# Seventy-eight extra matrix products on TensorE between the first stages of a decoder layer

### Which function is being tuned?

```python
x = x + attn(layernorm(x))                    # attn: x + mamba2(layernorm(x)*ln_w + ln_b)
x = x + xattn(layernorm(x), ctx, adj, mask)   # softmax(QK/4 + adj, masked) V, 16 heads of 16
x = x + ffn(layernorm(x))                     # x @ W[tile_of_position] + b

# mamba2:
zxbcdt = u @ in_proj_w.T                      # -> z, xBC, dt
xBC = silu(causal_conv4(xBC) + conv_b)        # -> x, B, C
h = h * exp(dt * A) + dt * x * B ; y = h . C  # scan over the sequence, 8 heads
y = (y + D * x) * silu(z); y = y * rsqrt(mean(y * y) + eps) * norm_w
return y @ out_proj_w.T
```

### What was edited?

A table `WARM` names eight stages and a count for each. When TensorE comes to one of them in the first batch, it first issues that many products of the 128x128 matrix `ones` with itself, into the first 128 columns of bank `pt[1]`, which nothing reads. They stand ahead of the stage's own waits, and carry no semaphore. Before the first of them TensorE waits until VectorE has filled `ones`.

```diff
+WARM = {('lnT',): 20, ('bc', 4): 6, ('bc', 0): 8, ('cum',): 8, ('v', 0): 8, ('seg', 0, 0): 14, ('v', 1): 4, ('intra', 0): 10}
...
+                def warm(n):
+
+                    for _ in range(n):
+                        mm(pt[1][:, 0:P], ones[:, :], ones[:, :], True, True)
+
                 def m(stg, b):
                     k = stg[0]
+                    if b == 0 and k == "lnT":
+                        pe.wait_ge(setup["dve"], 2)
+                    if b == 0:
+                        warm(WARM.get(stg, 0))
                     if b == 0 and k == "lnT":
                         pe.wait_ge(ident_in, total(ident_in))
```

### What did one profiled run look like?

How to read it: one execution, slowest core, us unless ns; L and a number is a source line. 1 busy time by engine, 2 the same in 40 slices (tenths; PEclk the granted TensorE clock), 3 DMA queues, 4 the chain that set the end, 5 groups by cost and what they waited for, 6 DMA issues and landing times. The chain is left out here.

```text
span 1228.6 us, 29870 instructions
## 1 busy us (share of the span) xinstructions
PE 1125.7 (92%) x10292; PEld 834.4 (68%) x10292; DVE 986.3 (80%) x2518; ACT 811.5 (66%) x1500; POOL 610.0 (50%) x531
## 2 busy tenths in 40 slices
PE   4678999999999999999999999999999999987797
PEld 2346677777777677767767776767777777766554
DVE  5867887888879887888878787988878887868686
ACT  2324786668676777678667876677567867677532
POOL 4554467336833574545742672447442682330376
PEclk9789999999999999999999999999999999999999
DMA  7042105400432023400531033302440042152013
GB/s 213 1 120 78 53 7 145 125 27 27 122 90 92 27 71 97 132 6 28 155 117 31 27 101 100 103 16 68 107 119 29 27 106 70 59 168 90 14 34 138
DMA packets 101812, 96.52 MB, mean 79 GB/s; under 512 B 17342, under 2 KB 76993, under 8 KB 100897
## 3 DMA queue, kind: packets, MB, share of 16 engines
q1 hardware_dynamic: 92912, 76.42, 20.3%
q0 software_dynamic: 6528, 17.57, 6.4%
q10 hardware_dynamic: 2224, 0.62, 0.2%
HBM read 71.49 MB, written 27.26 MB: 80 GB/s over the span
## 5 line engine op out<-in xcount | busy, mean ns | idle before, releaser
L1010 ACT ACTIVATE T<-T,nmx 128x512 f32<-128x512 f32 x512 | 369.3, 724 | 181.2 <-DVE nmx L1414 178.4
L1414 DVE CUSTOM_DVE_ANT_0 T<-ps,am 128x512 f32<-128x512 f32 x512 | 348.7, 685 | 97.9 <-PE ps L559 97.3
L755 PE MATMUL pt<-ident,T 128*128 128x128 f32 x2048 | 311.5, 275 | 13.7 <-ACT PT L972 12.9
L755 PEld LDWEIGHTS pt<-ident,T 128*128 128x128 f32 x2048 | 248.9, 142 | 89.3 <-issue 37.4
L559 PE MATMUL ps<-k_st,q_st 128*128 128x512 f32 x512 | 259.0, 506 | 12.7 <-DMA q_st<-q_d 12.1
L972 ACT COPY PT<-pt 128x512 f32<-128x512 f32 x352 | 201.8, 573 | 10.9 <-PE pt L755 10.8
L1502 POOL TENSOR_TENSOR dmask<-triu,dA 128x1024 fp32r<-128x1024 f32 x64 | 132.5, 2142 | 49.8 <-DVE dA L1212 49.8
L774 PE MATMUL po<-PT,va 128*17 128x128 f32 x4096 | 139.3, 277 | 16.0 <-issue 8.1
L774 PEld LDWEIGHTS po<-PT,va 128*17 128x17 f32 x4096 | 103.7, 98 | 39.8 <-issue 38.4
L559 PEld LDWEIGHTS ps<-k_st,q_st 128*128 128x128 f32 x512 | 97.8, 191 | 43.0 <-issue 22.0
L1477 POOL TENSOR_TENSOR xc<-xc,ygT 128x512 f32<-128x512 f32 x90 | 120.3, 1337 | 7.5
(11 more groups left out here) (230 smaller groups left out, 1954.5 us busy)
## 6 DMA issues: line engine op xcount, KB each, us to landing
k_st<-k_d SPq DMA_DIRECT2D x256, 64.0 KB, 2.2
q_st<-q_d SPq DMA_DIRECT2D x256, 64.0 KB, 2.5
am<-in_mask SPq DMA_DIRECT2D x8, 1024.0 KB, 5.5
k_d<-kp SPq DMA_DIRECT2D x32, 256.0 KB, 2.6
am<-in_adj POOLq DMA_DIRECT2D x8, 1024.0 KB, 10.5
q_d<-qp SPq DMA_DIRECT2D x128, 64.0 KB, 1.6
xio<-in_x SPq DMA_DIRECT2D x8, 512.0 KB, 4.4
xio<-in_ctxT SPq DMA_DIRECT2D x8, 512.0 KB, 4.0
```

What stands on the lines that cost most here:

```text
L755: ins = pe.transpose(pt[u % 2][:, kt * P:(kt + 1) * P], T[:, u % RING, kt * P:(kt + 1) * P], ident[:, :])
L1010: act.activation(T[:, u % RING, :], T[:, u % RING, :], ACT.Exp, bias=nmx[:, u % RING:u % RING + 1], scale=-1.0).then_inc(sems["probs"], 1)
L1414: dve.tensor_tensor_reduce(T[:, u % RING, :], ps[(a * UNITS + u) % S_BANKS][:, :], ams[a % 2][:, qt, :], -1.0, 3e38, ALU.add, ALU.min, nmx ...
```

### How long did it take before?

| what | before |
|---|---|
| time, median of 3 runs (lowest to highest) | 1230.88 us (1230.84 to 1231.61) |
| time of the profiled execution, and its span | 1230.39 us, 1228.6 us |
| TensorE busy | 1125.7 us, 92% of the span |
| VectorE busy | 986.3 us, 80% |
| ScalarE busy | 811.5 us, 66% |
| GpSimd busy | 610.0 us, 50% |
| first product of the attention units starts | 109.7 us from the start |

### What happened to the run time?

About level: a run takes 0.39% less time than it did.

With the 78 products the kernel took 1226.47 us (median of 6 runs, 1222.81 to 1231.16) against 1231.24 us for the kernel before in the same comparison (6 runs, 1228.14 to 1234.86). The ratio is 0.9961, 95% interval 0.9944 to 0.9978: faster by 4.8 us, between 2.7 and 6.9.

What follows compares the result with a forecast made beforehand. TensorE's list was taken to bound the kernel from about 150 us. Gains of 0.5 + 2.5 + 1.0 = 4.0 us off 1230.9 us gave 1226.9 us, between 1223.0 and 1230.2.

Steps and rivals of the forecast that it cites:

- What brings the first attention product forward reaches the end almost whole.: From about 150 us TensorE is busy over 97% at full clock, so moving the 109.7 us product moves the end.
- The first projection gets back up to 1.8 us, of which VectorE passes on 0.5.: First projection, at 15.67 us and taking 3.75 us, returns 1.8 us; VectorE's chain of convolutions passes on about 0.5.
- which no clock moves: The 4.48 us wait before seg ends with VectorE's scaling of wout, said to be unaffected by the clock.
- Up to 3.5 us between 50 and 59 us, counted as 1.0.: Stretch from 50 to 59 us: up to 3.5 us could return, called doubtful and counted as 1.0 us.
- The reason given: Before seg, 14 fillers at full clock end in 1.7 us; the gap left may let the clock fall again.
- 1.6 us on intra and about 1.2 behind it, so 2.5 us: Stage intra returns 1.6 us, the products behind it, without a gap to 73 us, about 1.2; together about 2.5.
- The products cost 0.12 us each at full clock, 0.23 at half.: Cost of the 78 added products, estimated from the timeline: 9 to 18 us in all.
- They delay nothing.: The added products lie nearly all inside TensorE waits of 2 to 11 us, so they delay nothing.

### Why was the prediction right?

The forecast was 1226.9 us, on the ground that products issued in TensorE's waits keep its clock up and so shorten the first batch's stages. That main cause is shown: TensorE's granted clock, kept at its upper level for more of the time by the work that was added, shortens these stages. The changed kernel took 1226.47 us against 1231.24 (ratio 0.9961, 0.9944 to 0.9978). With the same 78 products cut to one column each, the ratio was 1.0018 (0.9999 to 1.0037), and the transposes at 11.5 us took 1.94 us again in place of 1.06. The Trainium skill, "TensorE: Matmul & The Clock Gate", section "What's actually happening", says that the lower clock is the default and that activity releases it. By that rule work in the waits should shorten the stages behind them, and these two kernels agree.

Point by point:

- "What brings the first attention product forward reaches the end almost whole." Right: that product came 4.34 us earlier, and the last group of products 3.92 us earlier. (TensorE was busy 96% of the time from 150 to 1075 us in the kernel before, not over 97%.)
- "The first projection gets back up to 1.8 us, of which VectorE passes on 0.5." The first half holds: this projection ended at 17.68 us in place of 19.42, 1.29 us by its own duration and 0.45 us because it started earlier, behind faster transposes. The second was mis-sized: VectorE's scaling of wout, the end of that chain, moved from 48.79 to 47.05 us, so 1.74 us came through whole. VectorE had idled 1.87 us ahead of its first convolution before, waiting for what ScalarE makes of the projections, and the chain behind followed one for one. The forecast had also called this scaling something "which no clock moves".
- "Up to 3.5 us between 50 and 59 us, counted as 1.0." It came to 0.3 us: intra's lead is 2.07 us where the scaling of wout already had 1.74. The reason given was wrong in part. The fill was not over in 1.7 us: 14 products took 3.29 us and left a gap of 0.76 us. The clock fell all the same, to a share of 0.66 from 50 to 55 us, and z still became 3.35 us earlier at VectorE. That lead was lost on VectorE, which ran into GpSimd's decay mask, a step that the forecast's sum did not have: the multiplication of Gm into L took 2.91 us, and 1.21 us once the mask was made to start behind it.
- "1.6 us on intra and about 1.2 behind it, so 2.5 us" (the parts add to 2.8). Measured 2.32 us, from intra's lead of 2.07 us to 4.39 us at stage o. Intra went from 3.58 to 2.00 us; behind it two waits of 0.50 and 0.23 us opened.
- "The products cost 0.12 us each at full clock, 0.23 at half." Wrong by a factor of two: 0.24 us each at full clock (10 products, which are 20 instructions, in 2.39 us), and 0.35 us each in the first twenty. The estimate fits one matmul instruction, as in a transpose; an fp32 product here is two. In all they took 22.7 us, not 9 to 18.
- "They delay nothing." They delayed nothing on the path. They did overrun two short waits: v 0 was free to start at 40.24 us, when ScalarE's work on zt ended, and started at 41.36, and v 1 stood behind eight instructions of 1.05 us; neither result was needed soon. In a kernel that differs only in that GpSimd's mask starts later, the overrun did come onto the path: the ten ahead of intra held it until 61.44 us though its inputs were ready near 59.
- A term that the forecast did not have: the stages bc 0 and k 0, two projections in a row at about 24 us. They took 3.84 us in all three profiles with full-sized products ahead of them and 5.4 to 5.6 us in four of the five without. The profile before was the fifth, so the forecast could not read this loss from it, and the 4.34 us between the two profiles do not contain it.

The sum 1.74 + 0.3 + 2.3 = 4.3 us replaces 0.5 + 1.0 + 2.5 = 4.0 us. That the totals agree so well is partly luck: two terms missed by 1.2 and 0.7 us, in opposite ways, and the measured gain of 4.8 us is itself known only to between 2.7 and 6.9.

What stays open is the share of each place. With the products ahead of lnT, bc 4, v 1 and intra alone the ratio was 0.9966 (0.9952 to 0.998), nearly the whole gain. With the first two of these alone it was 1.0014 (0.9994 to 1.0033), with the last two alone 0.9988 (0.9966 to 1.001), with the four between them alone 1.0008 (0.9987 to 1.0028). A single profile does not settle it either, as the last section shows.

### What carries over to other kernels?

Filler work on TensorE can pay where a wait is followed by a run of its stages on the path; here 78 products brought 0.39%. Size it from the duration of the same kind of instruction (a product, not a transpose), and keep it inside the wait, because it becomes the path as soon as the other engines are faster. Before a gain on one engine is booked, look at what the next one will then run beside: here 3.35 us at VectorE became 2.07 because of GpSimd. And where the clock itself varies from run to run, judge a change of a few tenths of a per cent by medians, and use the single trace only for the mechanism.

### What did the runs show of the hardware?

Where the clock falls and rises is not fixed by the program. In four profiles no full-sized product stood ahead of the first projection: the kernel before, the one with one-column products, the one with products ahead of v 1 and intra alone, and the one with the middle four places alone. There this projection took 3.75, 3.75, 3.40 and 3.75 us, but the second one took 2.02, 3.75, 1.96 and 1.96 us. And in a kernel that differs from the changed one only in that GpSimd begins a later decay mask after VectorE's multiplication into L, TensorE has the same list, and its waits from 20 to 40 us were the same to 0.01 us; yet v 0 took 2.98 us in the changed kernel (clock share 0.66 from 40 to 45 us) and 1.89 us in the other (1.00). The Trainium skill, "TensorE: Matmul & The Clock Gate", section "What's actually happening", calls the chip's activity window free-running and says that the point of transition therefore varies from run to run; the trace agrees.

The scatter of the kernel goes with this clock. Of the 31 runs of the kernel before (1225.23 to 1238.52 us), the 13 with a mean granted clock of at most 0.981 have a median of 1234.87 us, the 10 with 0.985 or more one of 1229.96 us. The changed kernel's runs have a mean clock of 0.988 to 0.993. The execution profiled with only the first two places filled took a span of 1235.9 us with its first attention product at 109.67 us, so 1126.2 us for the rest, against 1119.3 us in the changed kernel; the rest of both lists is the same. Its clock also fell in the attention: the share was 0.99, 0.99 and 0.98 in the three stretches of 100 us from 100 to 400 us, and 1.00 in each in the changed kernel.

Waits much shorter than those that the change set out to fill went with a fall: in the changed kernel the clock share was 0.66 from 50 to 55 us after waits of 0.76 and 1.22 us before the two seg stages, with fillers ahead of the first wait and products behind both.

The clock column begins with 1.00 before the first recorded change. In the kernel before it reads 1.00 from 10 to 20 us, while the transposes took 1.94 us (1.06 in the changed kernel) and the projection 3.75 us. The durations show the lower of the two levels, so they are to be trusted over the column there.

GpSimd's decay mask of chunk 1 holds VectorE up, and by a lot. In the eight kernels profiled, two operations on am took 2.72 to 3.72 us in the seven profiles where they ran beside it and 0.83 us where they did not. The multiplication of Gm into L took 2.91 us in four profiles and 1.21 us in four, and nothing between; it took 2.91 us where the mask was still running when it began. The mask took 4.11 or 4.12 us in those four and 3.93 us in the others. The Trainium skill, "GPSIMD Engine Reference", section "8. Key points", says that the two share SBUF interfaces and contend when VectorE has two SBUF inputs or runs in a 2-port mode. The multiplication has two such inputs, and the trace agrees for it; which mode the operations on am ran in, no row shows.
